# Sorted experts on one core: gathers and scatters of 39 tiles issued in another order

**Profile.** The page is one execution under the profiler, slowest core; times in us unless marked ns, Lnnn a source line. Parts: engine busy times, 40 slices in busy tenths (PEclk is TensorE's granted clock), DMA queues, the critical chain, the costliest instruction groups (busy, mean ns, idle before and its releaser), DMA issues. The chain is left out here.

```text
span 2902.3 us, 52878 instructions
## 1 busy us (share of the span) xinstructions
PE 2555.7 (88%) x15633; PEld 1306.6 (45%) x15633; DVE 2035.1 (70%) x3105; ACT 1660.4 (57%) x3397; POOL 424.5 (15%) x652
## 2 busy tenths in 40 slices
PE   6788884999999999959399999967999999999766
PEld 2588872433333333348244444423433333333366
DVE  5544445788888888353378888856788888888253
ACT  4222211377787787725237677650678887777624
POOL 1322202000000000027311211112000000000045
PEclk8888876699999999969769999985899999999968
DMA  1000002010110110025311111102101101110135
GB/s 43 1 1 0 0 0 80 15 30 16 29 29 18 26 29 22 1 65 169 117 33 45 38 36 44 34 5 80 30 16 30 29 22 22 29 28 9 42 94 167
DMA packets 52841, 110.53 MB, mean 38 GB/s; under 512 B 10474, under 2 KB 28356, under 8 KB 46596
## 3 DMA queue, kind: packets, MB, share of 16 engines
q1 hardware_dynamic: 44644, 96.92, 12.6%
q0 software_dynamic: 4992, 10.23, 1.1%
q10 hardware_dynamic: 3104, 2.05, 0.3%
HBM read 87.54 MB, written 20.84 MB: 37 GB/s over the span
## 5 line engine op out<-in xcount | busy, mean ns | idle before, releaser
L509 DVE TENSOR_REDUCE Fmaxes<-Fm 128x1 f32<-128x1024 f32 x512 | 603.3, 1220 | 100.4 <-PE Fm L273 98.9
L509 DVE TENSOR_REDUCE Hmaxes<-Hm 128x1 f32<-128x1024 f32 x512 | 603.3, 1220 | 99.9 <-PE Hm L273 98.2
L420 ACT ACTIVATE Fprob<-Fs 128x512 f32<-128x512 f32 x1024 | 528.6, 603 | 117.8 <-PE Fs L285 117.3
L420 ACT ACTIVATE Hprob<-Hs 128x512 f32<-128x512 f32 x1024 | 528.6, 603 | 117.7 <-PE Hs L285 117.2
L285 PE MATMUL Hs<-Hqa,Hka 64*128 64x512 f32 x1024 | 409.3, 466 | 5.5 <-ACT Hprob L420 5.1
L285 PE MATMUL Fs<-Fqa,Fka 64*128 64x512 f32 x1024 | 408.7, 466 | 5.9 <-ACT Fprob L420 5.2
L905 ACT ACTIVATE Lprob<-Ls 128x512 f32<-128x512 f32 (+3 forms) x640 | 301.7, 541 | 128.3 <-PE Ls L786 127.4
L273 PE MATMUL Hm<-Hka,Hqa 64*128 64x512 f32 x1024 | 351.2, 461 | 19.5 <-DMA Hka<-H_kparts 15.9
L273 PE MATMUL Fm<-Fka,Fqa 64*128 64x512 f32 x1024 | 350.1, 460 | 19.6 <-DMA Fka<-F_kparts 16.0
L273 PEld LDWEIGHTS Hm<-Hka,Hqa 64*128 64x128 f32 x1024 | 162.3, 195 | 277.5 <-DVE Hmaxes L509 253.3
L273 PEld LDWEIGHTS Fm<-Fka,Fqa 64*128 64x128 f32 x1024 | 162.1, 195 | 277.0 <-DVE Fmaxes L509 252.7
(11 more groups left out here) (564 smaller groups left out, 2836.2 us busy)
## 6 DMA issues: line engine op xcount, KB each, us to landing
FEw<-in_L_ffn_W SPq DMA_DIRECT2D x39, 256.0 KB
HEw<-in_L_ffn_W SPq DMA_DIRECT2D x39, 256.0 KB, 2.8
Fqa<-F_qparts SPq DMA_DIRECT2D x64, 128.0 KB
Fka<-F_kparts SPq DMA_DIRECT2D x64, 128.0 KB
Lqa<-L_qparts SPq DMA_DIRECT2D x64, 128.0 KB
Lka<-L_kparts SPq DMA_DIRECT2D x64, 128.0 KB
Hqa<-H_qparts SPq DMA_DIRECT2D x64, 128.0 KB
Hka<-H_kparts SPq DMA_DIRECT2D x64, 128.0 KB
```

What stands on the lines that cost most here:

```text
L420: nc.scalar.activation(prob[:, kt % PSLOTS, q0:q1], seat(kt, n)[:, 0:q1 - q0], ACT.Exp, scale=SCALE).then_inc(expd, 1)
L509: nc.vector.reduce_max(maxes[:, qt, half:half + 1], mps[j % 2][:, 0:width], AX.X)\
```

**Timings so far.**

| | before |
|---|---|
| median time, us | 2904.49 |
| time of the profiled execution, us | 2904.46 |
| span of its trace, us | 2902.3 |
| PE busy, whole span | 2555.7 us (88%) |
| DVE busy | 2035.1 us (70%) |
| ACT busy | 1660.4 us (57%) |
| POOL busy | 424.5 us (15%) |

**Task.**

```python
m = _layernorm(x, ln2_g, ln2_b)
xt = m.reshape(-1, Dd)
probs = softmax(xt @ Wg)                       # 8 experts
wts, idx = top_k(probs, 2)
wts = wts / sum(wts)
h1 = gelu(einsum('td,edf->etf', xt, W1) + b1)  # 128 -> 512
ye = einsum('etf,efd->etd', h1, W2) + b2       # 512 -> 128
sel = ye[idx, arange(T)]
return x + sum(wts[..., None] * sel)
```

**Patch.** The first four gathers are issued, and then for each tile k first gather k + 4 and then scatter k. A gather from the fifth on waits for the transpose of the tile four before it, where it waited for the landing of that tile's gather.

```diff
@@ -1313,7 +1313,7 @@
                 def gather(k):
                     s = k % KEEP
                     if k >= KEEP:
-                        pool.wait_ge(x_in[s], moved_at(s, k // KEEP))
+                        pool.wait_ge(turned, k - KEEP + 1)
                     nc.gpsimd.indirect_dma_start(xs[:, k, :], None, m_d[:, :],
                                                  bass.IndirectOffsetOnAxis(rows[:, 1, k:k + 1].bitcast(U32), 0))\
                         .then_inc(x_in[s], 16)
@@ -1329,9 +1329,11 @@
 
                 pool.wait_ge(kept, 16)
                 pool.wait_ge(step, at["tokens"])
-                for k in range(TILES):
+                for k in range(KEEP):
                     gather(k)
                 for k in range(TILES):
+                    if k + KEEP < TILES:
+                        gather(k + KEEP)
                     scatter(k)
```

**Estimate beforehand.** GpSimd was taken to bound the expert stage; 17 us of later last scatter plus 1 to 2 us for the last tile gave 18.5 us per layer, 37 us for both, so 2941 us, range 2932 to 2958 us.

**After the run.** The kernel now needs 1.3% more time.

The changed kernel takes 2939.78 us (median of 6 runs, 2934.32 to 2946.02), against 2904.21 us for the kernel before (6 runs beside them, 2899.39 to 2904.63). The ratio is 1.0126 (95% interval 1.0109 to 1.0143): 35.6 us slower. The profiled execution took 2940.03 us, with a span of 2937.8 us.

A forecast was written before the change was run, and what follows sets the result against it.

The forecast's parts named there:

- What bounds the stage: Expert stage: GpSimd bounds it, one gather and one scatter taking 2.56 us against PE's 1.86 us per tile.
- The main cause: GpSimd queue: the number of operations stays and they move behind later events, the last scatter starting 17 us later.
- 72 operations: GpSimd from the first output to the start of scatter 38: scatter 0, 34 pairs, three scatters, 91 to 92 us.
- the late last tile: End of each expert stage: the last gather comes late and PE still works off two tiles, adding 1 to 2 us.
- 18.5 was set for each: Loss per layer: 17 us of later last scatter plus 1 to 2 us for the last tile; 37 us for both.
- called the layers the same: Both layers have the same rows, so the loss is 2 x 18.5 = 37 us.
- slow landings and a lower PE clock: Long side: gather landings slower than the pairs, or a lower PE clock under new idle, would add more; unsized.
- PE's idle: Inside the expert loop: the PE idle that appears there costs nothing by itself.
- 2878.39 us: End of the kernel before: taken as the last output, with the last scatter reaching its DMA 4 us later.
- the other side: Rival: cheaper alternating GpSimd operations fit PE's 1.86 us, saving about 4 us per layer, 2897 us; faster had chance 0.04.
- The wait that was named first: After four gathers, gather 4 must wait for the first transpose, at 2802.14; no separate size given.

**Why the prediction was right, and where it was short.**

- **What bounds the stage.** The prediction took GpSimd for the bounding engine, at about 1.28 us for each of 39 gathers and 39 scatters, against 1.86 us of PE per tile. This held. Before the change GpSimd never stood idle for longer than its usual 0.30 us from the first gather to the last scatter, but it ended only 3.0 us (last expert stage) and 3.8 us (the other) after the last output was ready, so PE was close behind. After the change it alone sets the end: when PE transposed the rows of the first four tiles over and over and so waited for no late gather, the kernel still took 2938.1 us. The Trainium skill, "DMA: Bandwidth & Descriptors", section Issuing engine by pattern, names GpSimd as the engine for indirect transfers. The trace agrees in so far as all 78 of a layer run there one after another, with medians of 0.97 us for a gather and 0.99 us for a scatter and 0.30 us ahead of nearly every one.
- **The main cause.** The prediction said that the work on GpSimd stays the same and gets idle ahead of it. After the change GpSimd stood idle 13.7 us for the first transpose and 4.8 us for the first output in the last expert stage (14.0 and 4.8 us in the other), where the kernel before had put 34 gathers. The old order with only these two waits added took 2936.2 us against 2903.4 us for the kernel before beside it. The new order with 18 gathers ahead, which has no such idle, took 2906.0 us. This shows the cause: the idle alone brings 32.8 us, where the change lost 35.6 us, and without the idle all but 2.6 us go.
- **The number of operations on the path.** From the start of the first scatter to that of the last the prediction counted 72 operations at 1.26 to 1.28 us, 91 to 92 us. Measured were 93.8 and 95.3 us. Without the waits beyond the usual gap they are 92.3 us in both layers, so 1.28 us each (a gather 0.97 us and a scatter 0.99 us in alternation, where they take 0.95 and 0.97 us among their own kind); the rest is waiting.
- **The term that was too small.** "1 to 2 us" was set for the late last tile. At the end GpSimd waited 0.7 + 0.8 us beyond the usual gap, as said. But in the last expert stage it also waited 1.5 us near the start for outputs that came late behind a late gather, so 3.0 us there in all. From the first gather to the last scatter that stage took 21.1 us longer than before and the other 18.7 us, where 18.5 was set for each. Half of the difference between the two lies in the kernel before, where the other stage took 1.2 us more (100.1 against 98.9 us), which the prediction left out when it called the layers the same. The prediction named slow landings and a lower PE clock as risks and gave them no place in its sum. That the total came so near, 2939.8 for 2941 us, is partly luck: the two stages lost 39.8 us in the profiled execution, not 37, and the rest of that execution was 4.3 us shorter, a difference of the size that one kernel's own runs show (2934.3 to 2946.0 us).
- **PE's idle.** The prediction said that the idle of PE inside the loop costs nothing by itself. It costs little. With the gathers waiting for the landing four back, letting PE go on without them took 2.0 us off the last expert stage and 3.0 us off the other; 1.5 and 1.6 us of this are the waits at the end, which the term for the last tile has.
- **One row misread.** The 2878.39 us taken for the last output was the last but one, which the chain of waits names although no scatter waited for it. The last output of the kernel before started at 2879.4 us, was ready at 2879.7, and the last scatter started at 2882.8 us. So at most 3.0 us in the last stage and 3.8 us in the other, not 4 in each, were to be had on the other side, and the pace of a tile is 1.88 us. Nothing else hung on it.
- **The wait that was named first.** The prediction began with the fifth gather waiting for the first transpose. That wait costs nothing by itself: with the wait for the landing four back in its place and the new order kept, the kernel took 2941.8 us, and the idle stood ahead of the first scatter in one piece of 18.2 us. What costs is a scatter, which must wait for the first output, standing ahead of gathers that could already go.

**What to carry to other kernels.**

An engine with a small share of busy time over the whole span can be the one that bounds a stage: add its operations there, with the gap ahead of each, and compare with the stage's length. If it bounds, its queue order should keep it fed from the first moment at which anything can be issued; an operation that waits for the pipeline's first result belongs behind as much ready work as fills that wait. Here 4 gathers ahead of the first scatter took 2939.8 us, 18 took 2906.0 us and all 39 took 2903.4 us; no other number was run. The Trainium skill, "DMA: Bandwidth & Descriptors", section Rules for kernel authors, advises to issue a DMA early, compute, and wait for it late. This case agrees on the first part for a whole queue: the gathers that were issued late are the ones that stood behind a waiting scatter.

**What the runs showed of the hardware.**

In one place of this trace a short starvation of PE was followed by a half clock, and the delay was passed on. In the H stage of the changed kernel, a gather issued at 2826.76 had landed only for a transpose at 2831.24, while expert weights were being loaded; the chain of waits gives its DMA 4.44 us, and the gathers of this stage whose landing the profile gives took 2.4 to 3.1 us. The view of PE's line (start us, us, engine, line, op, idle ahead and its end), with the scatter that suffered:

```profile
2831.24 0.33 PE L1346 MATMUL HEx<-tab,HExs 128*128 128x128 f32 x1 [1.63 <-DMA HExs<-HE_tokens,HErows]
...
2832.82 2.04 PE L1355 MATMUL HEh<-HExg,HEw 128*128 128x128 f32 x8 [0.22 <-issue]
...
2836.41 1.06 PE L1355 MATMUL HEh<-HExg,HEw 128*128 128x128 f32 x8
...
2837.24 0.98 POOL L1326 DMA_INDIRECT HE_chosen<-HEys,HErows  x1 [1.73 <-DVE HEys L1604]
```

And the same stretches by window (columns as above):

```profile
2829.00:2832.00 3.00, 1.37 (x12) 1.13 (x11) 0.39 (x1) 1.14 (x4) 2.09 (x4) 1.00 0.58 195
2832.00:2835.00 3.00, 2.78 (x16) 2.62 (x15) 0.37 (x2) 0.04 (x1) 2.29 (x3) 0.64 0.22 72
2835.00:2838.00 3.00, 3.00 (x24) 3.00 (x23) 1.14 (x3) 1.53 (x6) 1.27 (x2) 0.79 0.33 109
```

Three windows of 1 us within them:

```profile
2833.00:2834.00 1.00, 1.00 (x5) 1.00 (x6) 0.00 (x0) 0.00 (x0) 0.74 (x1) 0.50 0.24 66
2834.00:2835.00 1.00, 1.00 (x7) 1.00 (x6) 0.00 (x0) 0.04 (x1) 0.69 (x2) 0.50 0.19 66
2835.00:2836.00 1.00, 1.00 (x7) 1.00 (x6) 0.41 (x1) 1.00 (x4) 0.52 (x1) 0.50 0.01 0
```

PE was busy 1.37 of 3 us, and then the granted clock stood at 0.50 from 2833 to 2836, the level of 1.2 GHz; eight matmuls took 2.04 us, where at 2.4 GHz they took 1.06. From 2841 on, with PE busy 61.4 of 70.6 us, the clock was at 1.00. That the weight loads made the gather late was not tested, nor was the clock by itself. The other surprise is small: a gather or scatter costs GpSimd 0.02 us more in alternation than among its own kind (medians of 968 and 987 ns against 947 and 972 ns).
